# A table of four step orders for the first attention stage

## What was changed

`run_schedule` reads the order of a step from a table, one of four orders by the step's number modulo four. For `l1` and `causal` the four orders are the old one. For `tok` they differ: `w` stands in other places, the strips come in other orders, `o` stands after the first exponential of its step and `s` at the head of its step. The waits that named a fixed first or last strip ask the table instead.

```diff
+        ORDER = {
+            "tok": ("e0 m1 t e3 m2 e1 m3 m0 e2 w", "m1 m3 e2 o m0 w e0 e3 m2 e1", "s m1 m0 e3 e2 e0 e1 m3 w m2", "e0 m1 e2 m3 m0 e1 w e3 m2"),
+            "l1": ("m0 e2 m1 e3 M0 M1 E2 E3 t w m2 e0 m3 e1 M2 M3 E0 E1", "m0 e2 m1 e3 M0 M1 E2 E3 w m2 e0 m3 e1 M2 M3 E0 E1 o",
...
+        LATE = dict(m=0, M=0, e=5, E=5, t=4, w=6, o=9, s=10)
...
+        def strips_in_turn(st, name, tile):
+            order = ORDER[st][(tile + LATE[name]) % 4]
+            return [int(entry[1]) for entry in order if entry[0] == name]
...
-                for half in range(2):
-                    for j in range(2):
-                        run("m", 0, 2 * half + j)
-                        run("e", 5, 2 - 2 * half + j)
...
-                    if half == 0:
-                        once("t", 4)
-                        run("w", 6)
-                once("o", 9)
-                once("s", 10)
+                for name, *strip_no in ORDER[st][step % 4]:
+
+                    k = step - LATE[name]
                     if name in do and 0 <= k < 4 * units:
-                        do[name](k // 4, k % 4, *half)
...
+                        if name in "mMeEw":
+                            do[name](k // 4, k % 4, *map(int, strip_no))
+                        else:
+                            assert k % 4 == 0
+                            do[name](k // 4)
...
-                        pe.wait_ge(*pair.read(st, i, "m", 3, 3))
+                        pe.wait_ge(*pair.read(st, i, "m", 3, last(st, "m", 3)))
...
-                    pe.wait_ge(*pair.read(st, i, "e", jt, 1))
+                    pe.wait_ge(*pair.read(st, i, "e", jt, last(st, "e", jt)))
...
-                    if u >= 2 and h == 2:
+                    if u >= 2 and first(st, "e", jt, h):
                         act.wait_ge(*prob_used.at(st, (u - 2) // 4, (u - 2) % 4))
```

More of the change, by code:

```diff
@@ L435, in strip, with first, last @@
             return slice(32 * h, 32 * h + 32)
+        ORDER = {
[5 rows of a table added]
+        }
+        ORDER = {st: [order.split() for order in orders] for st, orders in ORDER.items()}
+        LATE = dict(m=0, M=0, e=5, E=5, t=4, w=6, o=9, s=10)
+        def strips_in_turn(st, name, tile):
+            order = ORDER[st][(tile + LATE[name]) % 4]
+            return [int(entry[1]) for entry in order if entry[0] == name]
+        def first(st, name, tile, h):
+            return h == strips_in_turn(st, name, tile)[0]
+        def last(st, name, tile):
+            return strips_in_turn(st, name, tile)[-1]
         def run_schedule(st, do):
@@ L443, in run_schedule @@
                         do["h"](lanes[1], PIECES[st][step // LATER[st]])
-                def run(name, late, *half):
-                    k = step - late
+                for name, *strip_no in ORDER[st][step % 4]:
+                    k = step - LATE[name]
                     if name in do and 0 <= k < 4 * units:
-                        do[name](k // 4, k % 4, *half)
[L450 to L453, removed]
-                for half in range(2):
-                    for j in range(2):
-                        run("m", 0, 2 * half + j)
-                        run("e", 5, 2 - 2 * half + j)
-                    for j in range(2):
-                        run("md", 0, 2 * half + j)
-                        run("ed", 5, 2 - 2 * half + j)
-                    if half == 0:
-                        once("t", 4)
-                        run("w", 6)
-                once("o", 9)
-                once("s", 10)
+                        if name in "mMeEw":
[3 more added lines that the diff above has]
+                            do[name](k // 4)
         @block.tensor
@@ L533, in scores @@
                     n, src, g = units[i]
-                    if it == 0 and h == 0:
+                    if it == 0 and first(st, "m", 0, h):
                         if st == "causal":
@@ L572, in shifted @@
                 def shifted(i, jt, h):
-                    if jt == 0 and h == 2:
+                    if jt == 0 and first(st, "e", 0, h):
                         pe.wait_ge(*pair.read(st, i, "t"))
@@ L623, in attention @@
                         piece(st, L, what)
-                run_schedule(st, dict(h=lambda L, what: piece(st, L, what), m=scores, md=scores_diagonal, t=turn_maxima, e=shifted,
-                                      ed=shifted_diagonal, w=weigh, s=turn_outputs))
+                run_schedule(st, dict(h=lambda L, what: piece(st, L, what), m=scores, M=scores_diagonal, t=turn_maxima, e=shifted,
+                                      E=shifted_diagonal, w=weigh, s=turn_outputs))
             def out_heads(st, L, w):
@@ L936, in shift @@
                         if i >= 2:
-                            act.wait_ge(*pair.filled(st, i - 2, "e", 3, 1))
+                            act.wait_ge(*pair.filled(st, i - 2, "e", 3, last(st, "e", 3)))
                         copy(qm_t[:, i % 2, :], pair.view_one(st, i, "t").bitcast(BF16)[:, 0:512]).then_inc(*pair.free(st, i, "t"))
@@ L1334, in maxima @@
                     dve.tensor_reduce(neg, ps, AX.X, ALU.max, negate=True).then_inc(*pair.free(st, i, "m", it, h))
-                    if st == "l1" and it == NT - 1 and h == 3:
+                    if st == "l1" and it == NT - 1 and h == last(st, "m", it):
                         for c in range(4):
@@ L1350, in shift @@
                         if i >= 2:
-                            dve.wait_ge(*pair.filled(st, i - 2, "e", 3, 1))
+                            dve.wait_ge(*pair.filled(st, i - 2, "e", 3, last(st, "e", 3)))
                         finish(dve, dve.tensor_tensor(q2_t[:, i % 2, :], pair.view_one(st, i, "t"), lanes[n].qs[:, g, :], ALU.add),
```

## The computation

```python
dots = jnp.einsum('bhid,bhjd->bhij', q, k) * scale
attn = jax.nn.softmax(dots, axis=-1)
out = jnp.einsum('bhij,bhjd->bhid', attn, v)
...
out_oe = cross_attn(jnp.concatenate((x_origin, x_emap), axis=0))
out_ol = cross_attn(jnp.concatenate((x_origin, x_lbp), axis=0))
return out_oe + out_ol
```

## Baseline

| what | value |
|---|---|
| median of 3 runs | 7383.58 us (7358.89 to 7385.83) |
| profiled execution, its own time | 7365.75 us |
| span of the profiled execution | 7363.9 us |
| TensorE matmul busy | 5764.2 us (78%) |
| VectorE busy | 3987.3 us (54%) |
| ScalarE busy | 2093.7 us (28%) |
| chain that ended last: TensorE, VectorE, ScalarE | 71%, 21%, 3% |
| mean granted TensorE clock | 0.777 |

### Its profile

The page is one execution under the profiler, slowest core; times in us unless marked ns, Lnnn a source line. Parts: engine busy times, 40 slices in busy tenths (PEclk is TensorE's granted clock), DMA queues, the critical chain, the costliest instruction groups (busy, mean ns, idle before and its releaser), DMA issues.

```text
span 7363.9 us, 84409 instructions
## 1 busy us (share of the span) xinstructions
PE 5764.2 (78%) x33472; PEld 3237.2 (44%) x33472; DVE 3987.3 (54%) x9362; ACT 2093.7 (28%) x3627; POOL 262.2 (4%) x228
## 2 busy tenths in 40 slices
PE   3787877878778787687876878768787687886888
PEld 1244542446434464344633446334463345633455
DVE  6554455545654546545465454654546545565455
ACT  1322223222233223232232322323214232141321
POOL 0000000000000000000000000000000000000000
PEclk9887777877778777786787877878778686786876
DMA  3000000000000000000000000000000000000000
GB/s 72 1 1 1 1 7 1 1 1 1 7 1 1 1 1 7 1 1 1 1 7 1 1 1 1 7 1 1 1 1 7 0 1 1 1 3 0 1 1 2
DMA packets 46008, 25.93 MB, mean 4 GB/s; under 512 B 40070, under 2 KB 44294, under 8 KB 45452
## 3 DMA queue, kind: packets, MB, share of 16 engines
q1 hardware_dynamic: 45580, 20.08, 1.2%
HBM read 15.66 MB, written 4.42 MB: 3 GB/s over the span
## 4 chain that ended last, share of the span: by engine, by line
PE 71%; DVE 21%; issue 3%; ACT 3%; DMA 1%; POOL 0%; SPq 0%; DVEq 0%; ACTq 0%
PE pair L728 14%; PE pair L544 8%; PE heads_bank L609 6%; PE pair L580 6%; PE pair L409 4%; PE pair L410 4%; PE pair L411 4%; PE pair L490 3%; PE pair L592 2%; DVE mc_t L1334 2%; PE pair L687 1%; PE turned_bank L544 1%; PE pair L554 1%; PE pair L811 1%; PE pair L723 1%
## 5 line engine op out<-in xcount | busy, mean ns | idle before, releaser
L930 ACT ACTIVATE prob_t<-pair 128x512 f32<-128x512 f32 (+3 forms) x1560 | 841.9, 576 | 1186.4 <-PE pair L580 483.6
L490 PE MATMUL pair<-identb,arena 128*128 128x128 bf16 x2304 | 265.3, 305 | 1083.5 <-ACT arena L911 700.7
L728 PE MATMUL pair<-whole,arena 128*128 128x64 f32 (+2 forms) x5760 | 1057.6, 362 | 0.0
L728 PEld LDWEIGHTS pair<-whole,arena 128*128 128x128 f32 (+2 forms) x5760 | 1008.5, 272 | 83.8 <-issue 70.9
L544 PE MATMUL pair<-arena 32*128 32x512 f32 (+3 forms) x3024 | 974.2, 643 | 18.8 <-DVE prod L1663 17.9
L1334 DVE TENSOR_REDUCE mc_t<-pair 128x1 f32<-128x512 f32 (+2 forms) x1080 | 642.4, 642 | 352.2 <-PE pair L544 248.6
L580 PE MATMUL pair<-q_t,arena 32*128 32x512 f32 (+3 forms) x2240 | 784.6, 640 | 4.3 <-DVE q_t L1352 4.2
L490 PEld LDWEIGHTS pair<-identb,arena 128*128 128x128 bf16 x2304 | 227.5, 140 | 1113.5 <-ACT arena L911 745.2
L1447 DVE TENSOR_TENSOR prod<-pair,rows 128x1024 f32<-128x1024 f32 (+2 forms) x192 | 188.2, 980 | 749.1 <-PE pair L728 749.1
L911 ACT ACTIVATE arena<-arena 128x512 bf16<-128x512 bf16 (+1 forms) x160 | 114.4, 715 | 1652.9 <-DVE arena L1300 1652.9
L409 PE MATMUL pair<-xt,w_ab 128*128 128x512 bf16 (+2 forms) x1200 | 518.4, 432 | 9.4 <-DVE prod L1663 4.6
(11 more groups left out here) (324 smaller groups left out, 8217.0 us busy)
## 6 DMA issues: line engine op xcount, KB each, us to landing
x<-in_x SPq DMA_DIRECT2D x16, 384.0 KB, 4.2
prob_t<-in_split SPq DMA_DIRECT2D x6, 512.0 KB, 3.4
whole<-in_whole SPq DMA_DIRECT2D x1, 2774.0 KB
skew<-prob_t SPq DMA_DIRECT2D x1, 2264.0 KB, 26.6
out<-rows SPq DMA_DIRECT2D x16, 128.0 KB, 1.9
scan_t<-skew SPq DMA_DIRECT2D x1, 1224.0 KB, 6.2
rope<-in_whole SPq DMA_DIRECT2D x8, 64.0 KB
prob_t<-in_split SPq DMA_DIRECT2D x16, 32.0 KB, 2.1
```

Source lines behind the costliest of these rows:

```text
L490: mm = pe.transpose(ps[:, s * 512 + t * P:s * 512 + (t + 1) * P], L.parts[:, src * NT + t, 2 * s:2 * s + 2, :].rearrange("p a d -> p (a d) ...
L728: mm = pe.matmul(o[:, e * 64:(e + 1) * 64], hid[0:rows, t * P:(t + 1) * P], w2, start=bias is None and e == 0 and k == 0, stop=True, skip_ ...
L930: act.activation(pb, ps, ACT.Exp, scale=0.25 if st == "causal" else 1.0).then_inc(*pair.free(st, i, "e", jt, h))
```

## A guess before measuring

It took TensorE, waiting for banks, to bound the first attention stage: fewer waits against an extra round of about 1.0 us gain 0.8 to 1.2 us a unit, times 64 units 50 to 75 us, so 7325 us, between 7270 and 7380.

## On the chip

New time over old: 0.9856, so faster.

The kernel after took 7266.32 us (median of 4 runs, 7254.03 to 7276.81) beside 7371.24 us for the kernel before on the same chip (7358.84 to 7385.83): a ratio of 0.9856, 95% interval 0.9827 to 0.9886, so 1.4% faster, about 105 us. The profiled execution has a span of 7274.9 us; TensorE's mean granted clock is 0.775 (before 0.777), VectorE and ScalarE are busy for the same time as before within 0.5%.

The account below looks back on a forecast made before the run.

Parts of the forecast that it names:

- what bounds the body: First attention stage: TensorE bounds it, but not at its peak; eight score matmuls between two weighings share seven banks.
- such a wait: First attention stage: the eighth score matmul waits for the first one's bank, about 0.9 us of every 4.0 us step.
- the size for a full unit: First attention stage, four steps: 15.3 to 15.7 us for 16.5, a gain of 0.8 to 1.2 us.
- The wait of about 0.85 us before the turned maxima: First attention stage, new order: a wait that stays before the maxima are turned, about 0.85 us a unit.
- the copy of the heads' bank matters little: First attention stage: moving this copy matters little, since it is not on the path of the bank wait; no size given.
- times 64 units: First attention stage, whole kernel: the unit's gain of 0.8 to 1.2 us, times 64 units, gives 50 to 75 us.
- The step that the prediction worked its cost from: First turn's first attention stage: last matmul starts at 250.99 us, next weighing at 252.04; about 0.9 us of waiting.
- what happens behind the stage: Outside the first attention stage: nothing else changes order, since the other two stages keep theirs; no time was forecast.
- The opposite case: First attention stage: extra round paid, waits only move, ending near 7440 us; slower by over 0.5% had chance 0.09.
- the ninth round of strips: First attention stage: a unit has nine rounds of four strips instead of eight, about 1.0 us more.

## Afterwards

### Why the prediction was right in kind and too small

The prediction said 7325 us, faster by some 50 to 75 us; the kernel takes 7266 us, 105 us less, which is 4 us below the range it gave.

In a turn the stage has eight units of four steps, and each step has one weighing. The body is here the 24 steps from the third weighing to the 27th, the tail the five steps behind them, in which no score matmuls for the maxima are left.

The main cause of the gain is where the full-array steps (the weighing and the two turnings) stand among the score matmuls. It took 7.6 us a turn from the body and, at full clock, 4.7 us from the tail (17.35 to 12.67). With 0.1 us ahead of the body that is 12.4 us a turn, 99 us in eight turns, beside the 105 us measured.

Right: what bounds the body. In the old order eight matmuls stood between two weighings and shared seven banks, so the eighth waited for the first to be computed and read. The weight loads for the exponentials waited for maxima for 12.4 us of a turn before, and 1.3 us after. With shorter maxima in the old order, the wait in a step fell from 0.80 to about 0.5 us and the step from 4.00 to 3.74 us. With the new places alone and the old alternation of scores and strips kept, the kernel took 7269.64 us, nearly the 7266.32 of the whole change, and the stage saved 14.0 of 15.55 us a turn. The Trainium skill's page TensorEngine Tiling (Array Packing), in Performance Considerations under PSUM Bottleneck, says that array packing speeds up the matmuls but not the emptying of PSUM, which may then become the limit; the 0.80 us wait for a maximum agrees. The prediction put such a wait into every step; the step with the outputs' turning, 3.94 us long before, names none.

Nearly right: the size for a full unit. A gain of 0.8 to 1.2 us was forecast and 1.20 measured (16.39 to 15.19 us). The forecast unit of 15.3 to 15.7 us is missed by 0.1, since it was taken off 16.5, a mean over the whole turn with its tail. The wait of about 0.85 us before the turned maxima is there with 0.81 us. That the copy of the heads' bank matters little held: moved alone, with the outputs' turning, it gave a ratio of 0.9992 (0.9969 to 1.0015).

Wrong: the step "times 64 units", which took a turn as eight equal units. In the tail another wait sets the pace: in the old order only two matmuls stand between the last exponential of a tile and its weighing, and TensorE's matmuls stand idle for 1.16 us at such a weighing, its weight loads for 2.0. At the forecast rate of 0.8 to 1.2 us a unit the five steps would have given 1.0 to 1.5 us a turn; they gave 7.9 (20.53 to 12.67 us), half of what the stage gained. Of this 4.7 us, 37 us in eight turns, come from the order, and the weighing's idle time in a turn fell by nearly as much, from 5.2 to 0.8 us. With the new orders in these five steps alone the tail was 3.4 us shorter; 1.2 us come from the later place of the weighing just ahead of them. The other 3.2 us are the clock: the old tail ran at 1.2 GHz for part of its time in seven of eight turns. That part is no gain in the whole: the two kernels have about the same time at half clock, 3284 and 3274 us by the mean clocks, and with the copy and the outputs' turning moved alone the old tail ran at full clock in every turn and the kernel was no faster. The step that the prediction worked its cost from is one of the body.

Put at nothing without a reason: what happens behind the stage. The stage gained 121 us over eight turns of the two profiled executions, whose spans differ by 89, so 32 us were given back (16 by the medians). Without that the time would have been near 7250 us, so that the forecast is missed by so little is in part luck. With the new orders in the tail alone, the stage was 6.6 us a turn shorter and the kernel 0.3% slower (7394.44 us), since the untouched rest of a turn (all outside the weighings of the first two attention stages) went from 692.5 to 703.2 us. With them in the body alone the kernel took 7290.47 us. The two parts therefore can't be added up from total times; in the stage itself they can: 7.6 us from the body and 7.9 from the tail make the 15.55, with a small rest ahead of the body.

The opposite case, that the ninth round of strips would be paid and the waits only move, did not come: the round is there, and a unit is still 1.20 us shorter.

What stays open is why the rest of a turn lands where it does in each kernel. Its length goes with its time at half clock (a correlation of 0.97 over 56 turns), but what sets that time in each turn was not found. Two more copies ahead of the rest, to shift its start, moved it by only 1.8 us a turn.

### What to carry to other kernels

Where independent producers feed a ring of N buffers and a step that uses the whole engine cuts them into groups, count the fillings between two cuts: here a group of eight on seven banks waited for its own first reader, and uneven groups of four to seven won although they cost an extra round. Read the last steps of a pipelined stage by themselves, since with one stream gone another dependency sets the pace; move the consumer later there. And where a clock moves, judge a part by its own stretch of the trace before the total: here the new orders in the last steps alone made the stage 6.6 us a turn shorter and the kernel 0.3% slower.

### What the runs showed of the hardware

The same untouched work differs from turn to turn by more than the 15.55 us that the stage gained in one. In the kernel after itself, the stretch from the second attention stage's last weighing to the next turn's first, in two turns of one execution:

```profile
567.50:1063.40 495.90, 381.93 (x2074) 259.74 (x2078) 262.08 (x613) 118.45 (x195) 24.42 (x20) 0.70 0.01 3
1469.20:1948.70 479.50, 365.27 (x2070) 245.82 (x2070) 262.12 (x613) 118.20 (x195) 24.42 (x20) 0.73 0.01 3
```

The columns are those of the stretches above. VectorE, ScalarE and GpSimd are busy alike within 0.3 us, and TensorE is busy 16.7 us longer at a granted clock of 0.70 than at 0.73. The rest of a turn is what lies outside the first and the second attention stage's weighings. Taking from the granted-clock records its time at 1.2 GHz, over the 56 full turns of the eight kernels traced here, the length of the rest follows it with a correlation of 0.97: about 0.42 us longer for each microsecond at half clock. The rest ranged from 681 to 706 us a turn, which over eight turns is more than the whole change. The Trainium skill's page TensorE: Matmul & The Clock Gate, in Part 1, says that the engine's default is the throttled clock and activity releases it; the traces agree in part. The clock fell in the old tail, where TensorE was busy for 15.30 of 20.53 us, and stayed at 1.00 in the new one, where it was busy for 11.86 of 12.67. But the old tail, with the same idle waits, also ran at full clock: in the last turn, in every turn of the kernel with shorter maxima (17.35 us), and in six of eight turns where the new orders stood in the body alone. So its idle time does not decide it alone.
